# Sums over gathered rows in four 32-column blocks of TensorE's array in place of two of 64

### What is the reference?

```python
in_agg = segment_sum(edge_feat, receivers, num_segments=N_NODES)
out_agg = segment_sum(edge_feat, senders, num_segments=N_NODES)
upd_in = concatenate([in_agg, out_agg, node_feat], axis=1)   # 3 x 64
hcat = relu(upd_in @ W1 + b1)                                # 256
return layernorm(x + hcat @ W2 + b2)                         # 64
```

### What does the change do?

Each matmul of `gather`, which had 64 columns of weights (all features of one part) and wrote 64 partitions, becomes two: features 0 to 31 and 32 to 63, each into its own 32 partitions. The moving operand of the two is the same. Values, PSUM places and everything outside this loop stay.

```diff
                             for a in range(2):
                                 t = a * THIRDS + j
-                                nodes = ps_agg[side][a * D:(a + 1) * D, :].rearrange("p (n i) -> p n i", n=8)[:, :, stripes]
                                 moving = hot[b][:, side, t, :].rearrange("p (n i) -> p n i", n=8)[:, :, 0:wide]
-                                mm = nc.tensor.matmul(nodes, part[:, side, t, :], moving, start=n == 0, stop=n == len(parts) - 1, skip_group_check=True)
+                                for f in range(2):
+                                    q = 2 * a + f
+                                    nodes = ps_agg[side][q * SLICE:(q + 1) * SLICE, :].rearrange("p (n i) -> p n i", n=8)[:, :, stripes]
+                                    mm = nc.tensor.matmul(nodes, part[:, side, t, f * SLICE:(f + 1) * SLICE], moving, start=n == 0, stop=n == len(parts) - 1, skip_group_check=True)
                 mm.then_inc(agg_ready, 1)
```

### What did one profiled run look like?

The page is one execution under the profiler, slowest core; times in us unless marked ns, Lnnn a source line. Parts: engine busy times, 40 slices in busy tenths (PEclk is TensorE's granted clock), DMA queues, the critical chain, the costliest instruction groups (busy, mean ns, idle before and its releaser), DMA issues.

```text
span 568.6 us, 16493 instructions
## 1 busy us (share of the span) xinstructions
PE 494.2 (87%) x5514; PEld 285.1 (50%) x5514; DVE 514.6 (90%) x1933; ACT 306.2 (54%) x644; POOL 331.6 (58%) x314
## 2 busy tenths in 40 slices
PE   2933757609999999999999999999999999999992
PEld 2933656505555455455555554555555545545550
DVE  7999999843999999999999999999999999999982
ACT  0100000003576676676676766766767767667665
POOL 2000000077777777777877777777778777787300
PEclk9999997758999999999999999999999999999997
DMA  4990000033466656656555656566565555555510
GB/s 100 243 259 13 1 2 2 1 62 60 93 131 151 144 122 157 140 129 150 131 133 139 141 135 139 126 148 142 125 151 124 138 136 142 135 140 124 143 70 37
DMA packets 75700, 66.20 MB, mean 116 GB/s; under 512 B 50600, under 2 KB 51624, under 8 KB 75144
## 3 DMA queue, kind: packets, MB, share of 16 engines
q1 hardware_dynamic: 59200, 43.12, 31.3%
q0 software_dynamic: 9408, 9.80, 11.5%
q10 hardware_dynamic: 7056, 12.85, 6.0%
HBM read 52.78 MB, written 12.95 MB: 116 GB/s over the span
## 4 chain that ended last, share of the span: by engine, by line
PE 76%; DVE 20%; issue 1%; DMA 1%; ACT 1%; POOL 0%; SPq 0%; POOLq 0%; DVEq 0%
PE ps_hid L918 30%; PE ps_hid L912 17%; PE ps_y L931 16%; PE ps_agg L901 13%; DVE room_b L598 10%; DVE room_a L525 2%; DVE room_b L576 1%; DVE upto L571 1%; DVE mates L561 1%; PE ps_y L875 1%; DVE mates L558 1%; DVE mates L556 1%; DVE rank_upto L586 1%; DMA rows_t<-rows_tiled_dram,slot_row 1%; DVE picked L582 0%
## 5 line engine op out<-in xcount | busy, mean ns | idle before, releaser
L461 POOL DMA_INDIRECT rows_t<-rows_tiled_dram,slot_row x294 | 327.5, 1114 | 199.5 <-DVE slot_row L614 109.6
L918 PE MATMUL ps_hid<-agg,w 64*128 64x512 f32 x784 | 176.4, 589 | 0.0
L770 ACT ACTIVATE room_c<-ps_hid,b 128x1024 f32<-128x1024 f32 x98 | 109.1, 1114 | 113.8 <-PE ps_hid L918 113.3
L789 ACT ACTIVATE y_t<-res,shift,rstd 128x64 f32<-128x64 f32 x392 | 135.3, 434 | 0.9 <-DVE shift L688 0.9
L918 PEld LDWEIGHTS ps_hid<-agg,w 64*128 64x128 f32 x784 | 75.9, 187 | 92.3 <-issue 92.3
L645 DVE TENSOR_SCALAR mates<-node_order,local 128x176 bf16<-128x176 bf16 x588 | 113.2, 293 | 0.0
L912 PE MATMUL ps_hid<-x_T,w 64*128 64x512 f32 x392 | 98.4, 621 | 0.0
L931 PE MATMUL ps_y<-room_c,w 128*32 128x256 f32 x1568 | 95.0, 382 | 0.2 <-ACT room_c L770 0.2
L901 PE MATMUL ps_agg<-mates,rows_t 128*64 128x168 bf16 (+1 forms) x588 | 70.1, 246 | 13.4 <-DVE mates L648 13.3
L901 PE MATMUL ps_agg<-mates 128*64 128x168 bf16 (+1 forms) x1176 | 72.9, 242 | 0.0
L931 PEld LDWEIGHTS ps_y<-room_c,w 128*32 128x32 f32 x1568 | 45.9, 109 | 32.8 <-issue 0.8
(11 more groups left out here) (107 smaller groups left out, 342.2 us busy)
## 6 DMA issues: line engine op xcount, KB each, us to landing
x_T<-x_cols_dram SPq DMA_DIRECT2D x49, 256.0 KB, 2.8
x_t<-x_dram SPq DMA_DIRECT2D x49, 256.0 KB
out_dram<-y_t ACTq DMA_DIRECT2D x49, 256.0 KB
rows_t<-rows_dram SPq DMA_DIRECT2D x294, 32.5 KB
room_b<-macro_flat SPq DMA_DIRECT2D x4, 1200.5 KB
rows_t<-rows_tiled_dram,slot_row POOLq DMA_INDIRECT x294
mates<-bin_flat SPq DMA_DIRECT2D x4, 392.0 KB, 6.0
w<-w_dram SPq DMA_DIRECT2D x2, 192.0 KB, 26.0
```

Of the source, the lines that this page charges most:

```text
L461: nc.gpsimd.indirect_dma_start(out=rows_t[m % 3][:, 0, t, :], out_offset=None, in_=rows_tiled[:, :], in_offset=bass.IndirectOffsetOnAxis(a ...
L770: nc.scalar.activation(hid[:, c, :], ps_hid[c][:].rearrange("p a n -> p (a n)"), ACT.Relu, bias=b_1[:, c:c + 1]).then_inc(relu_done, 1)
L789: last = nc.scalar.activation(y_t[b][:, n, :], res[b][:, n, :], ACT.Identity, bias=shift[b][:, n:n + 1], scale=rstd[b][:, n:n + 1])
L918: mm = nc.tensor.matmul(ps_hid[c][:, a, :], w_1[feats, part, c * P:(c + 1) * P], agg[feats, part, :], start=False, stop=part == 1, skip_gr ...
```

### How long did it take before?

| | |
|---|---|
| time, median of 3 runs | 569.89 us (569.45 to 570.08) |
| profiled execution, its time / its span | 570.36 us / 568.6 us |
| mean granted TensorE clock | 0.963 (9 tenths or more in every slice of the rounds) |
| busy: TensorE matmul, its weight loads | 494.2 us (87%), 285.1 us (50%) |
| busy: VectorE, ScalarE, GpSimd | 514.6 us (90%), 306.2 us (54%), 331.6 us (58%) |
| chain that ended last, by line | L918 30%, L912 17%, L931 16%, L901 13%, L598 10% |
| L901 matmuls, 128 rows to 64 columns, 168 or 176 wide | x1764, 237 to 357 ns each, median 240 |
| L931 matmuls, 128 rows to 32 columns, 256 wide, f32 | x1568, 382 ns each |

### What happened to the run time?

Faster: a run takes 0.53% less time than it did.

| | before | after |
|---|---|---|
| time, median of 12 runs each | 569.07 us (568.53 to 570.13) | 567.06 us (561.65 to 568.25) |
| ratio after / before | | 0.9947, 95% interval 0.9921 to 0.9973 |
| profiled execution, time / span | 570.36 / 568.6 us | 567.99 / 566.2 us |
| mean granted TensorE clock | 0.963 | 0.967 |
| first to last matmul start of layer 2 (all rounds) | 139.3 to 557.9: 418.6 us | 138.9 to 555.5: 416.6 us |

The ratio is taken from the means of the 12 runs: 0.5%, or 3.0 us. The medians lie 2.0 us apart; the means lie further apart because three of the runs after took only 561.65 to 563.47 us. The sums are now L903, layer 1 is L914 and L920, layer 2 is L933.

The account below looks back on a forecast made before the run. TensorE was taken to bound the kernel at the sums over gathered rows; 49 x (0.02 - 0.09) = -3.4 us from 569.9 us, part of it perhaps kept by VectorE, gave 567.5 us, range 564 to 592 us.

Parts of the forecast that it names:

- a saving of 3.4 us on TensorE: Steady stage of 49 pairs: stagger added and lost time removed give 49 x (0.02 - 0.09) = -3.4 us.
- 1.0 us was left out for VectorE: Beside the TensorE saving: VectorE, 90% busy, may keep a part, hence the forecast of 567.5 us.
- Twice the matmuls for the same time: Sums over gathered rows: 72 half-wide matmuls per pair run in 18 steps of the same 0.076 us.
- starts some 13 ns apart: Layer 2: four 32-column matmuls take 0.42 us where one takes 0.38, so the 19 ns per matmul needed is allowed.
- extra stagger: Start of the sums: steps of four matmuls instead of two add about 0.02 us per pair.
- a fixed price per load and matmul: Sums: 27 ns per load and matmul whatever the width, 1.95 us per stage, 594 or 599 us; slower by over 0.2%: 0.33.
- 0.09 for the late start: Between sums and layer 2: 0.09 us lost going from two blocks to four, expected to go with equal blocks.

### Why was the prediction right, and where its steps were off?

The forecast was 567.5 us (564 to 592) for a kernel of 569.89 us: a saving of 3.4 us on TensorE, of which 1.0 us was left out for VectorE, which might keep a part. The change measured 567.06 against 569.07 us, a ratio of 0.9947 (0.9921 to 0.9973), 2 us by the medians and 3 us by the means. The way, the place and the kind of the saving were right. That the time fits so well is in part luck, as the sizes below show.

**The main cause.** TensorE bounded the rounds, and in each of them it went from sums over gathered rows in two blocks of 64 columns to layer 2 in four blocks of 32. That change of width cost it 0.11 to 0.12 us up to layer 2's start and 0.03 us within layer 2. With the sums in blocks of 32 the stretch from the sums' first matmul to layer 2's first went from 1.49 to 1.37 us. Over all rounds that is worth about 7 us, of which GpSimd's gathers kept 5 (below). That it is the change of width, and not the width, three runs show. When only the last sixth of the sums was put in blocks of 32, the late start of 0.10 us moved to that place, and the kernel took 567.87 us against 568.93. When the sums alternated between the widths, with four changes more in a round, it took 592.28 us (2 runs), 23 us more. When one gather of six was taken off GpSimd and layer 2 was put in blocks of 64, with the sums left in 64, it took 560.75 us, where layer 2 in blocks of 32 took 567.31 us. The Trainium skill agrees (TensorEngine Tiling (Array Packing), Key Properties): changing the tiling mode, not just the tile, drains TensorE. The traces here put about 0.12 us on each change between 64 and 32 columns, in both directions; what TensorE does in that time they don't show.

**Twice the matmuls for the same time: right.** A step is one matmul in each column block, started together. The forecast said that 72 half-wide matmuls stream in the same 18 steps of 0.076 us as 36 did, since four of 32 columns already ran side by side in layer 2. The trace after has 18 steps in 1.37 us. The forecast read starts some 13 ns apart from layer 2's first four matmuls, 0.42 us where one takes 0.38; but each of those four takes 0.40 us. A later step has four in 0.40 us (line below) where one takes 378 to 379 ns, so the starts lie about 7 ns apart. In the sums after the change the starts of a step lie within 0.01 us. The 0.02 us of extra stagger that the forecast charged did not come.

```profile
315.11 0.40 PE L931 MATMUL ps_y<-room_c,w 128*32 128x256 f32 x4
```

**The rival, a fixed price per load and matmul: wrong here.** It took 27 ns from matmuls of 12 columns ahead of the rounds and made 594 to 599 us of it. With four column blocks a load and a matmul went out every 19 ns on average, for 72 in a row. The 27 ns were measured on matmuls that follow one another in the same columns of the array, which may be why they don't carry over; that was not tested. The Trainium skill (TensorE: Matmul & The Clock Gate, "Wait — 56ns, not 53.3ns?") puts a floor of about 25 ns under start-to-start times, however small the matmul is; the 27 ns fit it, and across different column blocks the trace of this kernel goes below it, with 19 ns on average.

**The size of the saving: mis-sized by half.** The forecast took 0.07 us per round net (0.09 for the late start, less 0.02 for stagger). TensorE's round fell from 8.71 to 8.56 us where nothing else held it, about 0.145 us: 0.10 for the late start, 0.01 in place of the 0.02 charged, since the first step of the sums got shorter and not longer (0.10 to 0.09 us), and 0.03 within layer 2, most of it in its first step (0.24 us behind blocks of 64, 0.22 behind blocks of 32).

**What gives part of it back: the wrong engine, and too little.** The forecast allowed 1.0 us for VectorE, 90% busy. It was GpSimd, and 5 us. Its six gathers took 8.66 us per round in the trace after, more than TensorE's 8.56, so it set the pace. The page before showed it as 58% busy, a share of the whole span: it counts the 114 us ahead of the first gather, and leaves out the 0.3 us of issue time ahead of each. Within the rounds it was busy 79 us of each 100 with 71 gathers, and with 71 x 0.3 = 21 us of issue time it had no pause left before the change either. With one gather of six replaced by a plain load, the change was worth 6.85 us (567.31 to 560.46), and VectorE, at 95 to 96 us busy in each 100, held up nothing. With the change, the rounds alone took 411.6 us with five gathers and 416.6 with six. One part is open: at the pace of the trace before, 8.53 us for six gathers, GpSimd would just have kept ahead of 8.56 us, but with the change it took 8.66 us, and no run shows why.

So the forecast time was met because two errors stood against each other: the saving on TensorE was about 7 us, twice the 3.4 forecast, and 5 us of it went to GpSimd's pace, where 1 was allowed for VectorE. The direction and the mechanism were foreseen; the closeness of the time was luck.

### What carries over to other kernels?

Where TensorE goes between stages with different block widths (64 and 32 columns here), look at the starts on each side of the seam: if the next step is due earlier than it comes, give both stages the same width, by whichever of the two is cheaper to rewrite, and don't mix widths within a stage. Before counting on a saving per round, add up for every other engine the time of its instructions and the issue time between them, within the rounds and not over the whole span; an engine at 58% busy can be the next bound. A chain of waits may put a late start under the stage behind it, so size a seam by starts.

### What did the runs show of the hardware that was not expected?

- Halving the width of the loads and doubling their number cost TensorE nothing with four blocks: 19 ns per load and matmul, kept up for 72 in a row.
- A change of block width cost about 0.12 us in either direction, 0.10 to 0.11 as a late start and the rest in a longer first step.
- The seams with layer 1, whose tiles have 64 rows and 128 columns, show the same in every kernel here. In the kernel before:

```profile
315.44 1.99 PE L912 MATMUL ps_hid<-x_T,w 64*128 64x512 f32 x8
317.26 3.60 PE L918 MATMUL ps_hid<-agg,w 64*128 64x512 f32 x16
320.79 0.27 PE L901 MATMUL ps_agg<-mates,rows_t 128*64 128x168 bf16 x2
```

  Layer 2's last step starts at 315.11 and its steps are 0.216 us apart, so layer 1 is due at 315.33 and starts at 315.44. Layer 1's second part has eight steps of 0.43 us (3.43 us on the chain of waits), so the sums are due at 320.69 and start at 320.79. Between the two parts of layer 1, which have the same tiles, no start is late. About 0.2 us of late starts per round is left there; no run took these seams away, so that the tile shape is their cause too is likely and not shown.
- GpSimd's gathers got slower in the rounds with the change, 1139 ns on average against 1114 before, with medians of 1000 and 999 ns; why was not tested. The length of the round alone doesn't settle it: with five gathers the average was 1164 ns without the change and 1158 with it. Three of the 12 runs after took 561.65 to 563.47 us. TensorE's rounds alone would allow about 563 us (an estimate: 560.46 us with five gathers, plus the 2.7 us by which the rounds begin later with six); whether GpSimd ran quicker in these three is open, as they were not profiled.
